# First chunk of a gated recurrence: its gate inputs from three products behind one first transfer, and a new table of places

### What does this kernel compute?

```python
# x: (4, 256, 128), cond: (4, 128); all matrices of the first stage are 128 x 128
vz, vr, vh = cond @ C_z + b_z, cond @ C_r + b_r, cond @ C + b
xz, xr, xh = x @ W_z, x @ W_r, x @ W
h = 0
for t in range(256):                       # strictly serial
    z = sigmoid(xz[t] + h @ U_z + vz)
    r = sigmoid(xr[t] + h @ U_r + vr)
    hh = tanh(xh[t] + (r * h) @ U + vh)
    h = (1 - z) * h + z * hh
x = x + running_mean_over_t(h)
x = x + attn_ffn(moe(x, cond))             # mixture of 8 experts, causal attention in
                                           # 16 heads, then a mixture of 4 experts
```

### What does the change do?

The pack `vec` and the columns of `ident`, the first 128 columns of x, W_r and C_r are put together into one pack `first`, which is transferred ahead of all else. Chunk 0's banks are filled by three products each (W, C with cond repeated over the 32 steps, identity with the bias repeated), in the order r, z, h. The recurrence's products with h = 0 at step 0 are left out. The C products with the four columns of cond, from which later chunks' biases are made, go into steps 1 to 3, and VectorE makes the biases there. Thirteen, six and four idle products of 384 columns at the start become ten. U is scaled in another order. WHEN, FILL and FILL_AFTER are replaced by other tables: tile 0's last stages stand some ten places earlier, tiles 1 to 3 up to about fifteen, and later tiles about where they were. The idle columns of FILL_AFTER sum to 12,320 before and to 10,112 after.

```diff
     "act.mixture": (
-        (186.01, 189, 195, 196, 199, 202,),
-        (254.01, 259, 261, 265, 273, 278,),
+        (175.01, 177, 179, 181, 185, 189,),
+        (248, 251, 253, 258, 263, 269,),
...
-        (610, 611, 612, 613, 614, 615,),
+        (607, 608, 609, 610, 611, 612,),
...
-FILL_LATE = 227
+FILL_LATE = 226
...
-FILL = {1: 0, 2: 1024, 3: 1024, 4: 1024, 5: 1024, 6: 1024, 7: 1024, 8: 1024, 9: 1024, 10: 1024, 11: 1024, 12: 1024,
+FILL = {1: 0, 2: 1024, 3: 992, 4: 1024, 5: 992, 6: 1024, 7: 992, 8: 1024, 9: 1024, 10: 1024, 11: 1024, 12: 1024,
...
-REC = [("W_z", P), ("W_r", P), ("W", P), ("U_z", P), ("U_r", P), ("U", P), ("C_z", P), ("C_r", P), ("C", P)]
-VEC = [("b_z", 1), ("b_r", 1), ("b", 1), ("n1", 1), ("n2", 1), ("cond", B), ("rbias", E1), ("qn", HD), ("kn", HD)]
+FIRST = [("W_r", P), ("C_r", P), ("ident", P), ("x", P), ("b_z", 1), ("b_r", 1), ("b", 1), ("n1", 1), ("n2", 1),
+         ("cond", B), ("rbias", E1), ("qn", HD), ("kn", HD)]
+REC = [("W_z", P), ("C_z", P), ("W", P), ("C", P), ("U", P), ("U_r", P), ("U_z", P)]
...
+            def gate_weights(kind, gate):
+                return part("first" if gate == 1 else "rec", (kind + "_z", kind + "_r", kind)[gate])
+
+            def fill_first(gate, bk):
+
+                mm(bk[:, 0:P], gate_weights("W", gate), part("first", "x"))
+                mm(bk[:, 0:P], gate_weights("C", gate), bcast(part("first", "cond"), 2, [P, B, TC]), start=False)
+                return mm(bk[:, 0:P], ident, bcast(part("first", ("b_z", "b_r", "b")[gate]), 2, [P, 1, P]), start=False)
...
                     if t:
+                        if t == 1:
+                            pe.wait_ge(u_ready, 4)
                         pe.wait_ge(R["kept_ready"], t)
...
                         pe.wait_ge(R["h_ready"], t)
+                        mm(at(bk_z, t), u_half[:, 0, :], h_of(t - 1), start=False).then_inc(R["z_acc"], 1)
+                        if t <= 3:
+
+                            mm(b0[:, (t - 1) * B:t * B], gate_weights("C", t - 1), part("first", "cond")).then_inc(rec_ps, 1)
                     else:
-                        mm(at(bk_r, t), u_half[:, 1, :], h_of(-1), start=False).then_inc(R["r_acc"], 1)
-                    mm(at(bk_z, t), u_half[:, 0, :], h_of(t - 1), start=False).then_inc(R["z_acc"], 1)
+
+                        fill_first(1, bk_r).then_inc(R["r_acc"], 1)
+                        pe.wait_ge(in_rec, 16)
+                        fill_first(0, bk_z).then_inc(R["z_acc"], 1)
+                        fill_first(2, bk_h)
+                        pe.wait_ge(u_ready, 1)
...
             pe.wait_ge(idle_ready, 1)
-            warm(13)
-            pe.wait_ge(in_rec, 2 * 16)
-            for gate in range(3):
-                last = mm(b0[:, gate * B:(gate + 1) * B], part("rec", ("C_z", "C_r", "C")[gate]), part("vec", "cond"))
-            last.then_inc(rec_ps, 1)
-            warm(6)
-            pe.wait_ge(in_ident, 16)
+            warm(10)
             pe.wait_ge(in_first, 16)
-            pe.wait_ge(gb_ready, 3)
-            for gate, bk in enumerate((bk_z, bk_r, bk_h)):
-                fill_x(gate, bk, 0)
-                fill_bias(gate, bk)
-            warm(4)
-            pe.wait_ge(u_ready, 4)
-            pe.wait_ge(dve_setup, 1)
...
+                for gate_ in range(3):
+                    yield next(at)
+                    dve.wait_ge(rec_ps, gate_ + 1)
+                    dve.tensor_scalar(gate_bias[:, gate_, :], b0[:, gate_ * B:(gate_ + 1) * B],
+                                      part("first", ("b_z", "b_r", "b")[gate_]), None, ALU.add).then_inc(gb_ready, 1)
...
-            for gate_, (name, f) in enumerate((("U_z", 0.5), ("U_r", 0.5), ("U", 0.25), ("U_r", -0.25))):
-                dve.tensor_scalar(u_half[:, gate_, :], part("rec", name), f, None, ALU.mult).then_inc(u_ready, 1)
+
+            dve.wait_ge(in_first, 16)
+            dve.wait_ge(in_rec, 16)
+            for k, name, f in ((2, "U", 0.25), (3, "U_r", -0.25), (1, "U_r", 0.5), (0, "U_z", 0.5)):
+                dve.tensor_scalar(u_half[:, k, :], part("rec", name), f, None, ALU.mult).then_inc(u_ready, 1)
...
+            sp.dma_start(packs["first"][0][:, :], first[:, :]).then_inc(in_first, 16)
             sp.dma_start(packs["rec"][0][:, :], rec[:, :]).then_inc(in_rec, 16)
-            sp.dma_start(packs["vec"][0][:, :], vec[:, :]).then_inc(in_rec, 16)
-            sp.dma_start(packs["cst"][0][:, 0:P], cst[:, 0:P]).then_inc(in_ident, 16)
-            sp.dma_start(x_sb[:, 0:P], xT[:, 0:P]).then_inc(in_first, 16)
-            sp.dma_start(packs["cst"][0][:, P:], cst[:, P:]).then_inc(in_cst, 16)
-            sp.dma_start(x_sb[:, P:NC * P], xT[:, P:]).then_inc(in_x, 16)
+            sp.dma_start(x_sb[:, 0:NC * P], xT[:, :]).then_inc(in_x, 16)
+            sp.dma_start(packs["cst"][0][:, :], cst[:, :]).then_inc(in_cst, 16)
```

More of the change, by code:

```diff
@@ L31 @@
     "act.exps": (
[8 rows of a table removed]
[8 rows of a table added]
     ),
     "act.mixture": (
-        (186.01, 189, 195, 196, 199, 202,),
-        (254.01, 259, 261, 265, 273, 278,),
-        (322, 327, 329, 331, 339, 344,),
-        (389, 391, 393, 395, 403, 408,),
+        (175.01, 177, 179, 181, 185, 189,),
+        (248, 251, 253, 258, 263, 269,),
+        (313, 315, 317, 322, 327, 333,),
+        (386, 389, 393, 396, 401, 406,),
         (457, 460, 465, 466, 469, 472,),
-        (523, 524, 525, 527, 528, 529,),
-        (571, 600, 603, 604, 607, 608,),
-        (610, 611, 612, 613, 614, 615,),
+        (520, 521, 522, 523, 524, 526,),
+        (568, 597, 600, 601, 604, 605,),
+        (607, 608, 609, 610, 611, 612,),
     ),
     "act.part1": (
[6 rows of a table removed]
[6 rows of a table added]
         (454, 454.01, 455, 459, 462, 475, 495, 498,),
[1 row of a table removed]
[1 row of a table added]
     ),
@@ L62 @@
         (104, 114, 115, 115.01, 116, 117,),
[L63 to L69, removed]
+        (176, 187, 187.01, 188, 189.01, 190,),
+        (232, 242, 242.01, 243, 243.01, 244,),
+        (302, 313.01, 314, 318, 319, 319.01,),
+        (364, 376, 376.01, 377, 377.01, 378.01,),
+        (432, 446, 446.01, 447, 447.01, 448,),
+        (499, 508, 509, 511, 512, 513,),
+        (551, 562, 563, 564, 565, 566,),
     ),
     "act.spreads": (
[8 rows of a table removed]
[8 rows of a table added]
     ),
     "dve.attention": (
[7 rows of a table removed]
[7 rows of a table added]
         (589, 590, 597, 599, 606, 607, 608, 609, 610, 614, 615, 616, 617, 618, 619, 624, 625, 626,),
@@ L101 @@
     "dve.mixture": (
[L102 to L105, removed]
+        (181, 182, 183, 194, 195, 196, 198,),
+        (259, 260, 261, 272, 273, 274, 275,),
+        (323, 324, 325, 336, 337, 338, 339,),
+        (397, 398, 399, 410, 411, 412, 412.01,),
         (467, 468, 469, 476, 477, 478, 480,),
-        (545, 547, 548, 560, 562, 564, 566,),
+        (543, 544, 545, 554, 555, 556, 557,),
         (611, 612, 613, 620, 621, 622, 623,),
@@ L123 @@
         (127, 128, 129, 129.01,),
[L124 to L127, removed]
+        (191, 192, 193, 193.01,),
+        (255, 256, 257, 257.01,),
+        (319, 320, 321, 321.01,),
+        (384, 386, 387, 387.01,),
         (448, 449, 450, 450.01,),
@@ L132 @@
         (105, 106, 112,),
[L133 to L138, removed]
+        (177, 178, 184,),
+        (233, 234, 240,),
+        (303, 304, 310,),
+        (365, 366, 373,),
+        (433, 434, 441,),
+        (499, 500, 506,),
         (575, 576, 579,),
@@ L151 @@
     "dve.setup": (
-        (0, 1, 2, 2.01, 3, 19, 20, 21, 22, 23, 24, 25,),
+        (0, 2, 4, 6, 7, 8, 8.01, 9, 10, 11, 12, 13, 14, 15, 16,),
     ),
     "pe.mixture": (
[8 rows of a table removed]
[8 rows of a table added]
         (456, 460, 463, 463.01, 464, 464.01, 465, 465.01, 466, 466.01, 467, 468, 469, 469.01, 471, 472, 473, 476,
          477, 480,),
[3 rows of a table removed]
[3 rows of a table added]
     ),
@@ L188 @@
         (115,),
[L189 to L192, removed]
+        (187,),
+        (242.01,),
+        (313,),
+        (376,),
         (446.01,),
-        (513,),
-        (632,),
+        (509,),
+        (638,),
     ),
     "pe.scores": (
[12 rows of a table removed]
[12 rows of a table added]
     ),
     "pe.values": (
[18 rows of a table removed]
[18 rows of a table added]
     ),
@@ L232 @@
         (7, 8, 9, 10,),
-        (18, 19, 20, 21,),
-        (30, 31, 32, 33,),
-        (41, 42, 43, 44,),
+        (19, 20, 21, 22,),
+        (29, 30, 31, 32,),
+        (42, 43, 44, 45,),
         (53, 54, 55, 56,),
@@ L242 @@
         (2, 3, 4, 6,),
-        (12, 13, 14, 16,),
-        (24, 25, 26, 27,),
+        (13, 14, 15, 16,),
+        (24, 25, 26, 28,),
         (36, 37, 38, 39,),
@@ L248 @@
         (72, 73, 75, 76,),
-        (84, 85, 86, 88,),
+        (84, 85, 87, 88,),
     ),
     "pool.mixture": (
-        (17, 22,),
-        (29, 34,),
-        (45, 46,),
+        (12, 18,),
+        (33, 34,),
+        (41, 46,),
         (57, 58,),
@@ L272 @@
```

(67 more changed lines are left out.)

### What does the profiler show before the change?

How to read it: one execution, slowest core, us unless ns; L and a number is a source line. 1 busy time by engine, 2 the same in 40 slices (tenths; PEclk the granted TensorE clock), 3 DMA queues, 4 the chain that set the end, 5 groups by cost and what they waited for, 6 DMA issues and landing times.

```text
span 569.5 us, 12902 instructions
## 1 busy us (share of the span) xinstructions
PE 559.7 (98%) x4670; PEld 500.2 (88%) x4670; DVE 305.8 (54%) x1709; ACT 256.2 (45%) x1159; POOL 88.9 (16%) x107
## 2 busy tenths in 40 slices
PE   9999999999999999999999999999999999999996
PEld 6777888788889988899999989999989999898785
DVE  2443455444655555566555665565555665652533
ACT  1333333335435455354544554445544555454551
POOL 3000000500051001500051003200141005205101
PEclk9999999999999999999999999999999999999998
DMA  8000000000000000000000000000000000000000
GB/s 339 8 2 1 2 1 2 2 1 2 1 2 1 6 1 2 1 2 5 2 2 1 2 6 2 2 2 6 2 2 1 2 6 2 1 6 1 0 2 9
DMA packets 2367, 6.26 MB, mean 11 GB/s; under 512 B 384, under 2 KB 1792, under 8 KB 2048
## 3 DMA queue, kind: packets, MB, share of 16 engines
q1 hardware_dynamic: 2304, 5.45, 2.6%
HBM read 4.92 MB, written 0.52 MB: 10 GB/s over the span
## 4 chain that ended last, share of the span: by engine, by line
PE 97%; ACT 1%; DVE 1%; issue 0%; POOL 0%; DVEq 0%
PE b L541 36%; PE bk_r L541 28%; PE bk_h L541 18%; PE bk_z L541 11%; PE b L544 4%; ACT p_t L934 0%; DVE nmax L1189 0%; ACT gf L949 0%; POOL rs L1361 0%; ACT p_e L921 0%; ACT xn_f L945 0%; DVE base L1303 0%; ACT ge L876 0%; DVE xn L1223 0%; DVE x L1213 0%
## 5 line engine op out<-in xcount | busy, mean ns | idle before, releaser
L846 ACT ACTIVATE tr<-bk_r 128x4 f32<-128x4 f32 x256 | 44.2, 173 | 148.0 <-PE bk_r L541 147.3
L987 DVE SCALAR_TENSOR_TENSOR g_in<-tr,hist 128x4 f32<-128x4 f32 x256 | 43.2, 169 | 99.1 <-ACT tr L846 96.6
L541 PE MATMUL bk_z<-hist,u_half 128*128 128x4 f32 x512 | 93.3, 253 | 0.0
L541 PE MATMUL bk_r<-kept,u_half 128*128 128x4 f32 x510 | 92.3, 252 | 0.0
L851 ACT ACTIVATE th<-bk_h 128x4 f32<-128x4 f32 x256 | 44.3, 173 | 105.8 <-PE bk_h L541 105.0
L541 PEld LDWEIGHTS bk_h<-g_in,u_half 128*128 128x128 f32 x512 | 77.7, 190 | 15.3 <-DVE g_in L987 2.2
L541 PE MATMUL bk_h<-idle 128*128 128x384 bf16 (+5 forms) x454 | 90.8, 301 | 0.0
L541 PEld LDWEIGHTS bk_r<-new,u_half 128*128 128x128 f32 x510 | 77.3, 190 | 14.6
L994 DVE SCALAR_TENSOR_TENSOR new<-tz,th 128x4 f32<-128x4 f32 x256 | 42.0, 164 | 82.9 <-ACT th L851 79.9
L541 PE MATMUL bk_h<-g_in,u_half 128*128 128x4 f32 x512 | 79.8, 226 | 0.2 <-DVE g_in L987 0.2
L541 PE MATMUL bk_r<-new,u_half 128*128 128x4 f32 x510 | 79.0, 225 | 0.0
(11 more groups left out here) (198 smaller groups left out, 884.4 us busy)
## 6 DMA issues: line engine op xcount, KB each, us to landing
ffn_sb<-ffn SPq DMA_DIRECT2D x1, 1986.0 KB, 11.6
mix_sb<-mix SPq DMA_DIRECT2D x1, 1416.0 KB, 7.3
rec_sb<-rec SPq DMA_DIRECT2D x1, 576.0 KB, 3.3
out<-fin SPq DMA_DIRECT2D x8, 64.0 KB, 1.5
x_sb<-xT SPq DMA_DIRECT2D x1, 448.0 KB, 4.4
cst_sb<-cst SPq DMA_DIRECT2D x1, 234.0 KB, 3.8
cst_sb<-cst SPq DMA_DIRECT2D x1, 64.0 KB, 3.4
x_sb<-xT SPq DMA_DIRECT2D x1, 64.0 KB, 3.1
```

What stands on the lines that cost most here:

```text
L541: return pe.matmul(o, w, r, start=start, stop=stop, skip_group_check=True)
L846: act.activation(tr[:, t % 2, :], at(bk_r, t), ACT.Tanh, scale=0.5).then_inc(R["r_act"], 1)
L987: dve.scalar_tensor_tensor(g_in[:, t % 2, :], tr[:, t % 2, :], 1.0, h_of(t - 1), ALU.add, ALU.mult).then_inc(R["g_ready"], 1)
```

### How long did it take before?

| | us |
|---|---|
| median of three runs | 571.24 (571.02 to 571.44) |
| the profiled execution's own time | 571.35 |
| its span in the trace | 569.5 |
| TensorE (PE) busy | 559.7 (98%) |
| VectorE (DVE) busy | 305.8 (54%) |
| ScalarE (ACT) busy | 256.2 (45%) |
| GpSimd (POOL) busy | 88.9 (16%) |
| mean granted TensorE clock | 0.997 of full speed |

### What was expected?

The serial recurrence of 256 steps was taken to bound the kernel, so an earlier first step shifts everything after it. 571.24 - 2.7 (start) + 0.3 (C products) = 568.8 us, range 567.4 to 570.2.

### What happened to the run time?

Faster: a run takes 0.63% less time than it did.

The kernel after took 567.13 us (median of 7 runs, 566.69 to 568.87), the one before 571.02 us (7 runs, 569.89 to 573.48): a ratio of 0.9937, 95% interval 0.9917 to 0.9957, 3.9 us less. The profiled execution took 567.00 us, its span is 565.2 us; TensorE is busy for 555.5 us of it and its mean granted clock is 0.997.

The account below looks back on a forecast made before the run.

Parts of the forecast that it names:

- The start: Start of the kernel, ahead of the recurrence: step 0's h product loads at about 7.1 us instead of 9.78, gaining 2.7 us.
- the end of the ten idle products: Start of the kernel, on TensorE: ten idle products of 0.33 us each end near 4.4 us.
- the first three products: First bank fills after the idle products: charged double the full-pace 0.22 us each, 1.3 us for the three.
- The C products in steps 1 to 3: Early recurrence: they add 0.22 us each on TensorE, mostly hidden by the wait for g_in; 0.3 us charged in all.
- The new places: 0: Moved work and fewer idle columns: same work and steps, so counted 0, with an error of about 1 us either way.
- The crowding: Recurrence: new places crowd TensorE, costing 0.1 us in some 45 steps, giving 573.3 us; chance of slower 0.03.
- Its other half: End of the kernel: the 2,208 fewer idle columns lie in TensorE's waits, so removing them counts 0.

### Why was the prediction right in its outcome, and where its steps missed?

The forecast was 568.8 us; 567.13 us was measured, 3.9 us under the kernel before. The main cause is the one it named. The recurrence is a strict chain of 256 steps and begins sooner: the h product of step 0 loads at 6.13 us in place of 9.78, and after the three steps with a C product the lead is 3.1 us. With the new start alone, under the old places, a lead of 2.84 us at step 3 was still 2.61 at the last step. The second cause is one that it had put at nothing, the order of work near the end: with the new places alone, under the old start, the recurrence ended 0.5 us earlier for the places' sake (0.91 in all, but 0.37 of it was there at the first step, before any place differs), and the stretch from there to xn, the normalised input of the last mixture, was 1.8 us shorter (69.59 in place of 71.42). In the kernel after itself the lead of 3.1 us, less 0.9 lost in a wait at step 5, plus 0.2 from the places in the recurrence and 1.8 behind it, makes up the 4.3 us between the two profiled executions, to within 0.1.

- **The start: mechanism right, size too small, and part of the excess is luck.** The forecast had a gain of 2.7 us for the h product of step 0, the pair of profiled executions has 3.65. TensorE starts its fills 0.99 us sooner (3.93 against 4.92), and loses the C products (1.04), the wait for VectorE's biases with its idle products (0.96), four idle products (0.60) and the r and z products with a zero state together with tanh and g_in (0.91); its fills are longer by 0.85 (2.20 against 1.35). That makes 3.65. The two mis-sized terms are the end of the ten idle products, taken as 4.4 us where the next load came at 3.93, and the first three products, charged 1.3 us at half pace where they took 0.86. The second varies from one execution to the next: in others the same six loads took 1.18 and 1.51 us, and the h product loaded at 6.40 and 7.01. The charge was fair; the execution profiled was a good one. The old start varies too: in traces of kernels that keep it the h product loaded at 9.26, 9.40 and 9.78 us, and with the new start at 6.10, 6.13, 6.40 and 7.01. The means are 3.1 us apart, so the start was undersized by some 0.4 us, and the other 0.6 are the two executions that happened to be profiled. The Trainium skill, TensorE: Matmul & The Clock Gate, Part 1: The HAM clock gate, says that the array is throttled by default until activity releases it, and that the moment varies between runs. On the moment these traces agree: the six loads took between 0.80 and 1.51 us.
- **The C products in steps 1 to 3.** Charged 0.3 us, measured 0.52: steps of 1.87 us in place of 1.69. The 0.22 us each were hardly hidden, since TensorE's idle products in the same place had already filled the wait for g_in: the h product's load stood 0.22 us behind g_in (8.00 against 7.78 us), in a step without a C product 0.05 (13.43 against 13.38).
- **A wait that the forecast didn't see.** VectorE's scaling of the ffn weights stood at places 10 to 16 in place of 19 to 25, and the start came forward while their transfer landed at 16.4 us (15.6 before). Step 5 stood 0.88 us behind it. With the scaling put back to 19 to 25 that step ended 0.91 us sooner and the last 0.81 sooner, and the kernel took 564.95 us in the median (6 runs, against 571.6 for the kernel before in the same set).
- **"The new places: 0" is the step that failed.** They brought 0.2 us inside the recurrence and 1.8 us behind it. The forecast argued that work and steps are the same, which they are. Inside the recurrence the sum came out near nothing, but of two parts: the lead fell by 1.7 us by step 127 (2.24 to 0.51) and grew by 1.9 from there to the last step. The crowding that the forecast named as the way to a slower kernel was real, and was paid back. For the stretch behind, it missed that behind the last step there is no recurrence to hide a wait, so that the order sets how long TensorE stands. The rest of tile 6's attention scores starts 18.0 us after the last step in place of 20.2, and the breaks of 0.7 us for ScalarE and 2.1 us for a softmax are gone from the chain, against new ones of 0.6 and 1.4 us. That the order as a whole does it was shown by runs (behind the new start, the new places from 499 on with all earlier ones as before gave 69.58 us from the last step to xn in place of 71.42); which of the moved pieces does it was read from the chain and not tried one by one. Its other half, that the idle columns lie in TensorE's waits, holds: without 8,288 of them the old kernel's last stretch was 71.39 us in place of 71.42.
- **Errors that cancelled in part.** The gain of the start was set 0.95 us too low for these executions and that of the places 2.0 too low; the costs of the C products and of step 5's wait were set 0.2 and 0.9 too low. That leaves 1.9 us in the span, where the median was 1.7 us under the forecast. The median lies 0.3 us below the forecast's range of 567.4 to 570.2. The forecast had started from 571.24 us; from there the measured ratio gives 567.6, just inside. That it is that near owes to luck: without the wait at step 5 that nobody had seen, the kernel would have been outside either way (566.18 us profiled with the scaling put back, 567.00 without).

The medians do not split as cleanly as the traces. From the normalised input of the last mixture to the end, the same 60 products took 11.66 us at a granted clock of 1.00, 13.19 to 13.23 at 0.84 to 0.87 and 14.69 at 0.76, in executions of different kernels; the clock falls to 0.50 (1.2 GHz) for a while there. TensorE had waited 1.7 us for xn just ahead of the fall, but it had done so too in the execution that stayed at 1.00. Such a difference of 1.5 or 3 us is as large as half the effect. In the profiled execution of the new start alone it took back 1.46 of the 2.61 us. The median of that kernel was only 1.45 us under its comparison (570.15 against 571.6), and that of the new places alone 1.8 us (569.79). The clock alone doesn't explain the first: its three runs of ten at a mean clock of 0.997 took 569.55 to 570.71 us, hardly less than the seven at 0.993 to 0.994 (569.74 to 570.69). So by the traces the start is the larger cause, and by the medians of the two alone that isn't shown.

Left open: on the later chips 12 of 27 and 6 of 14 runs of the kernel before took over 573 us, and no trace is of such a run. They raise its median: that of the other 15 of the 27 is 570.88 us. With the new start, one of 28 runs lay over 2.5 us above its kernel's median. A later change to full pace at the old start would fit, but wasn't shown.

### What carries over to other kernels?

When a chain of steps is brought forward, list what is queued at fixed places in it and waits for a transfer: a place that was free behind the old start cost 0.88 us behind the new one, and moving seven small instructions gave it back. Behind the last step of a serial stage, judge an order by the breaks in the chain that ended last and not by the sum of work; the same work in another order was 1.8 us shorter. Idle products are no gain to remove where they stand in waits (71.39 us against 71.42), and ahead of a long chain they may guard its pace: without ten of them the kernel was some 0.8 us faster, and two of eleven executions lost 140 us. Before a size is read from one pair of traces, look at how far the same stretch varies in other executions; here 0.6 of 3.65 us was that.

### What did the runs show of the hardware that wasn't expected?

Without six and four idle products at the start, two of eleven executions took 712 us in place of 570. None of the 96 runs of the kernels that kept ten or more idle products there took over 575 us. In the traced one TensorE ran at half pace for 317 us although it was busy nearly all the time (200.00 of 200 us in one window). The two products of a step that read new took 0.43 us before the change of pace and 0.28 after it, and a step of the first chunk 3.04 us in place of 1.69. The weight loads of the bank fills followed each other at 0.43 us in place of 0.22, a factor of two; that is the 1.2 GHz level in place of 2.4. The granted clock in the profile's windows read 1.00 through that whole stretch, so here the pace had to be read from the length of known products and not from that column. The Trainium skill, TensorE: Matmul & The Clock Gate, Part 1: The HAM clock gate, says that activity releases the throttle. Here a stand of 0.74 us at 6.5 to 7.3 us went with half pace through hundreds of microseconds of busy work, and the measurement decides. That the stand caused it isn't shown: nine executions of the same kernel went to full pace.
